# PE's program of a window-attention stage: one outer loop over images with an inner loop over thirteen strips

### What does this kernel compute?

```python
x = x + _L0_conv_ref(_gn(x), ...)   # attention in 8 x 8 windows, 8 heads of 16
x = x + _L1_conv_ref(_gn(x), ...)   # linear attention, depthwise conv, feed-forward
...
def _L0_conv_ref(x, ...):
    xn = (win - mu) * rsqrt(var + LN_EPS) * ln_gamma + ln_beta
    q, k, v = split(xn @ w_qkv.T + b_qkv, 3)
    attn = softmax(einsum('nhqd,nhkd->nhqk', q * scale, k))
    o = einsum('nhqk,nhkd->nhqd', attn, v)
    return o @ w_out.T + b_out
```

### Which lines change?

PE alone no longer calls `group_loop`. Its strips come from a loop of its own: strip 0, a loop over strips 1 to 11, and strip 12 of the first image; then an outer loop over the other three images, whose body is an inner loop over thirteen strips (the last strip of the image before and strips 0 to 11 of this one) and strip 12; and then the very last strip. The other engines keep `group_loop`. `step` no longer gets image and strip, but the group's number and the arguments of the group norm; in the outer loop that norm is always computed for both kinds of statistics, also for the last image, which needs only one of them. In the inner loop the group numbers that PE waits for depend on two loop registers.

```diff
-            def step(G, i, s, gg, near):
+            def step(G, gg, near, norms):
                 ng = 1 - gg
-                norms = at_norms(i, s) and gg == 0
...
-                if norms:
-                    group_means(i + 1, norms_at(i), 6)
-                    group_variances(i + 1, norms_at(i), 6)
+                if norms is not None:
+                    group_means(*norms, 6)
+                    group_variances(*norms, 6)
...
+            def strip(S, norms=None):
+                for gg in range(2):
+                    def near(k, g=S * 2 + gg if isinstance(S, int) else None):
+                        return g is None or 0 <= g + k < NG
+                    step(S * 2 + gg, gg, near, norms if gg == 0 else None)
+
             group_means(0, ((0, 0),), 6)
             group_variances(0, ((0, 0),), 6)
-            group_loop(pe, step, prologue, epilogue)
+            prologue()
+            strip(0)
+            with pe.Fori(1, GN_STRIP) as s:
+                strip(s)
+            strip(GN_STRIP, (1, norms_at(0)))
+            with pe.Fori(1, NIMG) as i:
+                with pe.Fori(0, STRIPS - 1) as t:
+                    strip(i * STRIPS + t - 1)
+                strip(i * STRIPS + GN_STRIP, (i + 1, norms_at(1)))
+            strip(NIMG * STRIPS - 1)
+            epilogue()
```

### What did one profiled run look like?

The page is one execution under the profiler, slowest core; times in us unless marked ns, Lnnn a source line. Parts: engine busy times, 40 slices in busy tenths (PEclk is TensorE's granted clock), DMA queues, the critical chain, the costliest instruction groups (busy, mean ns, idle before and its releaser), DMA issues.

```text
span 2587.4 us, 111806 instructions
## 1 busy us (share of the span) xinstructions
PE 2443.7 (94%) x45884; PEld 2110.6 (82%) x45884; DVE 2154.8 (83%) x4424; ACT 2136.7 (83%) x3757; POOL 1833.4 (71%) x1826
## 2 busy tenths in 40 slices
PE   3999789989998999899899999999999999999999
PEld 2777567766776777798799999999999999999998
DVE  5899789978997888667788888888888888888885
ACT  2778678767776787566599999999999999999998
POOL 2555455545555555566488888888888888888888
PEclk9999999999999999999899999999999999999999
DMA  4222122212221111344201111111111111100000
GB/s 148 80 83 81 46 94 78 78 61 94 78 78 47 58 50 51 106 131 123 85 29 43 37 38 43 40 43 37 38 44 40 43 37 38 43 26 22 21 18 25
DMA packets 55800, 152.28 MB, mean 59 GB/s; under 512 B 6608, under 2 KB 20944, under 8 KB 55632
## 3 DMA queue, kind: packets, MB, share of 16 engines
q1 hardware_dynamic: 55632, 149.93, 17.7%
HBM read 98.52 MB, written 51.38 MB: 58 GB/s over the span
## 4 chain that ended last, share of the span: by engine, by line
PE 84%; ACT 6%; DVE 6%; issue 3%; POOL 0%; DMA 0%; SPq 0%; DVEq 0%; POOLq 0%; ACTq 0%
PE bank L1321 11%; PE bank L1323 10%; PE bank L1322 10%; PE quad_banks L1321 8%; PE quad_banks L1322 8%; PE quad_banks L1323 8%; PE bank L1389 5%; PE quad_banks L1378 4%; PE bank L1404 3%; PE quad_banks L1482 3%; PE bank L1340 3%; PE bank L1482 3%; ACT prob L682 2%; PE bank L1310 2%; DVE vx L990 2%
## 5 line engine op out<-in xcount | busy, mean ns | idle before, releaser
L618 POOL TENSOR_TENSOR hl<-hf,hh 128x448 fp32r<-128x448 f32 x896 | 1025.8, 1158 | 168.2 <-ACT hf L817 154.9
L1197 DVE SCALAR_TENSOR_TENSOR bank<-oring,dw,bank 128x448 f32<-128x448 f32 x896 | 615.0, 686 | 20.0
L816 ACT ACTIVATE hh<-quad_banks,fc1i 128x448 fp32r<-128x448 f32 x896 | 582.4, 650 | 54.7 <-PE quad_banks L1323 46.0
L817 ACT ACTIVATE hf<-quad_banks,fc1i 128x448 f32<-128x448 f32 x896 | 583.7, 652 | 0.0
L1321 PE MATMUL quad_banks<-t1h,w_hi 128*128 128x448 f32 x896 | 328.5, 367 | 5.6 <-DVE t1l L1216 5.6
L1322 PE MATMUL quad_banks<-t1h,w_lo 128*128 128x448 f32 x896 | 328.1, 366 | 0.0
L1323 PE MATMUL bank<-hl,w_hi 128*128 128x448 f32 x896 | 327.9, 366 | 0.0
L1323 PE MATMUL quad_banks<-t1l,w_hi 128*128 128x448 f32 x896 | 327.6, 366 | 0.0
L1322 PE MATMUL bank<-hh,w_lo 128*128 128x448 f32 x896 | 327.4, 365 | 0.0
L1321 PE MATMUL bank<-hh,w_hi 128*128 128x448 f32 x896 | 327.1, 365 | 0.0
L529 POOL TENSOR_TENSOR xn_lo<-xn,xn_hi 128x512 fp32r<-128x512 f32 x112 | 128.1, 1144 | 191.9 <-ACT xn_hi L660 191.9
(11 more groups left out here) (195 smaller groups left out, 6064.5 us busy)
## 6 DMA issues: line engine op xcount, KB each, us to landing
ximg<-x SPq DMA_DIRECT2D x112, 448.0 KB, 3.4
ximg<-x_in SPq DMA_DIRECT2D x56, 448.0 KB, 3.4
x<-ximg SPq DMA_DIRECT2D x56, 448.0 KB, 2.5
y_out<-yb SPq DMA_DIRECT2D x112, 224.0 KB, 2.0
xs<-x_in SPq DMA_DIRECT2D x42, 448.0 KB, 3.4
wm<-wm_in SPq DMA_DIRECT2D x1, 512.0 KB, 5.4
w1f<-w_in SPq DMA_DIRECT2D x1, 512.0 KB, 8.7
w<-w_in SPq DMA_DIRECT2D x1, 512.0 KB, 9.6
```

The source lines that it names most:

```text
L618: g.tensor_tensor(hl[:, k, :], hf[:, k, :], hh[:, k, :].bitcast(F32), ALU.subtract).then_inc(hl_ready, 1)
L816: a.activation(hh[:, j, :], p, ACT.Gelu, bias=bias)
L817: a.activation(hf[:, j, :], p, ACT.Gelu, bias=bias).then_inc(hf_ready, 1)
L1197: m = d.scalar_tensor_tensor(acc, src, dw[:, k:k + 1], acc, ALU.mult, ALU.add)
```

### How long did it take before?

| | |
|---|---|
| median of three runs | 2586.67 us (2583.75 to 2592.45) |
| profiled execution: its own time, its span | 2589.18 us, 2587.4 us |
| busy share of the span: PE, DVE, ACT, POOL | 94%, 83%, 83%, 71% |
| chain that ended last: PE, ACT, DVE, issue | 84%, 6%, 6%, 3% |
| PE's waits from 0 to 1300 us put down to "issue", lines L1378, L1340, L1389 | 10.7, 7.7, 6.9 us in 15, 6, 10 waits |
| instruction queues in 500 to 620 us: q8, q14 | 0.31 MB, 0.03 MB |
| instruction queues in 372 to 473 us | none listed |

### What did the forecast say?

PE sets the pace and waits for first-run code at image boundaries: 20.7 us of excess, less 7 for DVE and 3 for backward entries, leaves about 11 us gained, hence 2576 us, range 2566 to 2587.

### Faster or slower?

The edit hardly moved the run time (+0.23%).

The changed kernel takes 2591.71 us (median of seven runs, 2588.37 to 2593.09), the kernel before 2585.25 us (2580.68 to 2592.45) beside it: a ratio of 1.0023, 95% interval 1.0014 to 1.0033. It is slower by 6.5 us, where the forecast was 2576 us, about 11 us less than before. Its profiled execution took 2590.91 us with a span of 2589.1 us.

A forecast was written before the change was run, and what follows sets the result against it.

The forecast's parts named there:

- the price of that jump: Two of three entries into PE's inner loop jump backward, to code perhaps pushed out: 1.5 us more each, 3 in all.
- the gain at strips 0 and 1: At three image boundaries, strips 0 and 1 run code already there: of 20.7 us excess, all but DVE's 7 comes back.
- DVE's third: Of the boundaries' 20.7 us excess, 7 us stay as DVE's, since its maxima end PE's wait at strip 0.
- the dearer waits: Inner loop waits combining two registers delay PE 0.5 us a strip, 19.5 us over 39 passes: 2595 us; slower, chance 0.11.
- terms that the prediction left at zero: Strip 12 with its norm and the last strip stay as they are; the stage's end moves one for one with PE's path.

### Why was the prediction wrong?

**What decided: the outer loop's jump back.** The step that failed is the price of that jump. The prediction gave each of the two later entries into the inner loop, which are reached by a jump back, 1.5 us more, 3 us together, and named no row for the figure. They cost 14.8 us: from the second transpose of strip 12 to the first of strip 13 the changed kernel takes 16.36 and 16.46 us, a second execution of the kernel before 9.05 and 8.95. With the three images written out behind one another, and all else as in the changed kernel, the time was 2574.32 us, with ratio 0.996 (interval 0.995 to 0.997) to the kernel before in place of 1.0023. With the jump put alone around the old sequence of strips it was 2602.62 us, 18.5 us more than before. So the two jumps are the main cause of the measured outcome; they took back more than all that the new shape had gained at strips 0 and 1, 11.8 us.

Of the 7.4 us of a jump, about 4.2 are the stop itself (4.60 us on "issue" where PE usually waits 0.3). The other 3 lie in the stretch behind it, at a granted clock of 0.50, where 140 matmuls take 7.00 us. Without the jump 143 matmuls at the same place take 4.20 us at 1.00 (stretch, its length, busy us and matmuls, granted clock, DMA share, GB/s):

```profile
534.60:538.80 4.20, 3.86 (x143) 1.00 0.39 115
```

The prediction had no term for the clock.

**Why a jump over one strip is free and one over two is not.** The instruction queue tells. Inside the inner loop it moves nothing, and PE jumps back each 16.83 us without a visible stop. The program of before has 16 copies of a strip for PE and moves 119 packets through the queue q8 (packets, MB, share of 16 engines' time):

```profile
q8 instruction: 119, 1.95, 0.3%
```

The changed kernel has six copies and moves 94:

```profile
q8 instruction: 94, 1.54, 0.3%
```

With the outer loop's images written out there are ten copies and 90 packets:

```profile
q8 instruction: 90, 1.47, 0.2%
```

A first pass over a copy, counting each turn of the outer loop, happens 16 times in the program of before and 10 times in these two, so six first passes fewer save 29 packets. In the changed kernel the four copies that the outer loop leaves out save nothing: the code is fetched again at each turn. With the jump around the old sequence there are eight copies, half of before, and 124 packets:

```profile
q8 instruction: 124, 2.03, 0.3%
```

So an inner pass and strip 12 are not both kept.

The fetch also shows at the stop itself. In the changed kernel two instruction packets start in 532.0 to 532.5 us, as PE's last matmul ahead of the stop ends, and none starts in the rest of it:

```profile
q8 instruction: 2, 0.03, 44.5%
```

All four jumps traced, two in each kernel with the outer loop, have such a pair at their start. But 44.5% of 16 engines over 0.5 us is about 1.8 us for each packet, less than half of the stop. What fills the rest of it is not shown.

The Trainium skill, "Runtime: NRT & Kernel Launch", section "Instruction fetch mechanics", says that a taken branch whose target lies outside the current window of two fetched pages must fetch that page before going on, and gives PE room for 2048 instructions in blocks of 256. In the loop of the kernel before a strip has about 627 matmuls (3763 in the 101 us of six strips) and as many weight loads, at least 1254 instructions. By the two-page window, 512 instructions by estimate, the jump back over one strip would stop PE too; it shows no stop and no packet, and the measurement decides. The room of 2048 agrees with the traces: by that figure one strip stays and two, about 2508 by estimate, do not. The same section calls the crossing of fetched blocks mostly hidden; here first passes in straight code have stops on "issue" of up to 1.7 us at the image boundaries, though that each is such a crossing is not shown.

**What held: the gain at strips 0 and 1.** The prediction counted 20.7 us of excess there in three boundaries, from the transpose in strip 0 to that in strip 2. It gave a third, 7 us, to DVE and took 13.7 us as the gain. Against the trace that it was made from, the gain was 13.4 us; against a second trace of the unchanged kernel, 41.04 - 36.32 + 41.97 - 36.66 + 37.13 - 35.34 = 11.8 us.

The reason given for DVE's third does not hold. PE's wait for DVE's maxima at strip 0, still 2.97, 1.44 and 1.44 us, ends ahead of the first transpose, so it lies outside the stretches that were counted. Inside them some 7.3 us of excess stay, of which PE's waits for DVE make up about 3 us. The granted clock is 0.95 in each of the three. With the images written out the third stretch has a clock of 1.00 and takes 34.17 us, 0.5 us above the loop's 33.66, against 35.34 us in the changed kernel. So a part of the rest is the clock's, and that the size of the term came out near 7 us is in part luck.

**What did not happen: the dearer waits.** The prediction's case for a slower kernel was that PE's waits on two loop registers delay each pass by 0.5 us. The strip takes 16.83 us in both kernels.

**The account**, changed kernel less the second trace of the unchanged kernel, spans 2589.1 - 2581.3 = 7.8 us:

| stretch | us |
|---|---|
| strips 0 and 1, three boundaries | -11.8 |
| last half of strip 12 into strip 13, two jumps (7.31 + 7.51) | +14.8 |
| the same at the first boundary, reached without a jump | -0.1 |
| first half of strip 12, and strip 13 itself, three boundaries | +0.8 |
| last two strips of the stage | +1.8 |
| everything behind the last transpose | +3.3 |
| start and loops | -0.9 |

Against the forecast, a gain of about 11 us, this is some 18.5 us off. The two jumps make 11.8 of them (14.8 less the 3 allowed), the smaller gain at strips 0 and 1 makes 1.9, and the rest lies in terms that the prediction left at zero. Most of these smaller terms are of the size by which two executions of one kernel differ: 2.4 us at one boundary and 1.7 us in the last two strips between two traces of the unchanged kernel.

**The end of the stage** is the largest of the terms left at zero. Behind the last transpose of the maxima the changed kernel takes 1534.6 us, the two traces of the kernel before 1532.4 and 1531.3. PE's windows from there, first two of the changed kernel (its last transpose is at 1054.51):

```profile
1054.50:1059.50 5.00, 3.86 (x142) 0.65 0.24 95
...
1069.50:1074.50 5.00, 5.00 (x22) 0.50 0.00 0
```

and the same two of the kernel before in its second trace (1049.98):

```profile
1050.00:1055.00 5.00, 3.81 (x174) 1.00 0.24 92
...
1065.00:1070.00 5.00, 5.00 (x94) 1.00 0.04 13
```

The changed kernel enters the next stage at the lower clock, and in the second window, where PE is busy throughout, it gets 22 matmuls done instead of 94, in part because it has come less far and its matmuls there are others. The low clock at the entry alone does not make the difference. With the jump alone around the old sequence the first two windows of 5 us have 0.68 and 0.63 and the next 1.00, and the stretch behind the last transpose takes 1532.5 us. With the images written out the first two have 1.00, the next two 0.76 and 0.55, and it takes 1534.6 us. So the longer time goes with the lower clock 10 to 20 us behind the last transpose. What makes the clock fall there in these programs is open. This part is not the jump's, as the kernel with the images written out has it too and is faster all the same.

### What carries over to other kernels?

Before putting a loop around a loop, ask what the outer jump lands on: in this kernel a pass of one strip repeats for free, and an outer body with two strips' code is fetched anew, at 7.4 us a turn, of which about 3 us lie at the lower clock behind the stop. Here fewer copies of code paid where each is run many times in a row: the inner loop of thirteen strips pays, the outer loop of three turns does not, and writing out the three turns keeps the gain (2574.32 us). Where an engine sets the pace, look at the granted clock behind a long stop as well: stops of 4.15 to 4.60 us cost some 3 us more there.

### What did the runs show of the hardware that was not expected?

- A jump back to code that is no longer held stopped PE for 4.15 to 4.60 us, and the granted clock was 0.50 to 0.55 in the 7 us or so behind it.
- A program with half as many copies of a strip moved more instruction packets (124 against 119), as both jumps let code be fetched again.
- Two executions of the same kernel differed by 6.1 us of span, 2.4 us of it from one strip 12 to the next strip 2 and 1.7 us in the last two strips of the stage. In both places the longer one has a stretch with a granted clock of 0.51 to 0.58 and the other 1.00.
